# Second stage: squares and turning of gathered rows with stationary matrices in halves of 64 columns

### What does this kernel compute?

```python
x = L0_attn_x                       # (8, 1024, 256), float32
xn = _layernorm(x)
# L0_attn, the linear recurrence, 512 channels with 16 states each:
h = _rmsnorm(xn, norm_w); u = h @ Win + b_in
u = causal depthwise convolution of u, 4 taps, + conv_b
def step(hc, u_t):
    hc = jnp.einsum('bdr,drs->bds', hc, A) + u_t[:, :, None] * Bv[None]
    y = jnp.einsum('bds,ds->bd', hc, Cv)
    return (hc, y)
attn = y @ Wout + b_out + xn
# L0_ffn, 16 routed experts (the top 2 of a softmax) and 2 shared ones:
xe = jnp.einsum('bsd,eod->bseo', xn, Wr) + br
ffn = xn + jnp.einsum('bse,bseo->bso', g_topk, xe) + shared
return x + attn + ffn
```

### What was edited?

The three squares of a group multiply with 64 columns of the stationary matrix at a time, in place of all 128. The turning of the gathered rows is no longer a transpose; it is a product of 64 columns of the rows, held stationary, with the identity as the moved operand, again for both halves. The doubling levels were in halves before and are left as they are, as is `product`.

```diff
+            halves = slice(0, P // 2), slice(P // 2, P)
+
             def turn(h, u):
                 i, q, r = TPB * h + u, u % 2, u % RX
                 pe.wait_ge(s_x[r], 16 * (TPB // RX * h + u // RX + 1))
                 if not isinstance(i, int) or i >= 2:
                     pe.wait_ge(s_XT, i - 1)
                 for k in range(KD):
-                    last = nc.tensor.transpose(psX[q][:, k, :], XE[:, r, k * P:(k + 1) * P], ident[:])
+                    for c in halves:
+                        last = nc.tensor.matmul(psX[q][c, k, :], XE[:, r, k * P + c.start:k * P + c.stop], ident[:], start=True, stop=True)
                 last.then_inc(s_psX, 1)
...
                         for j in range(GB):
                             lhs = Dm[z][:, j, :] if n == 0 else Dsq[z][:, (n - 1) % 2, j, :]
-                            last = nc.tensor.matmul(psA[z][:, j, 0:WIDE], lhs, XR[z][:, j, T - spare(0):T + NST + spare(0)],
-                                                    start=True, stop=True)
+                            for c in halves:
+                                last = nc.tensor.matmul(psA[z][c, j, 0:WIDE], lhs[:, c], XR[z][:, j, T - spare(0):T + NST + spare(0)],
+                                                        start=True, stop=True)
                         last.then_inc(s_sq[z], 1)
```

More of the change, by code:

```diff
@@ L1070, in power @@
                             pe.wait_ge(s_dt[z], (LEVELS - 1) * h + n)
-                        halves = slice(0, P // 2), slice(P // 2, P)
                         for j in range(GB):
```

### What did one profiled run look like?

The page is one execution under the profiler, slowest core; times in us unless marked ns, Lnnn a source line. Parts: engine busy times, 40 slices in busy tenths (PEclk is TensorE's granted clock), DMA queues, the critical chain, the costliest instruction groups (busy, mean ns, idle before and its releaser), DMA issues. The chain is left out here.

```text
span 1101.6 us, 27501 instructions
## 1 busy us (share of the span) xinstructions
PE 946.2 (86%) x7693; PEld 695.5 (63%) x7694; DVE 610.9 (55%) x1883; ACT 472.4 (43%) x1407; POOL 664.3 (60%) x623
## 2 busy tenths in 40 slices
PE   5999989907979798988989895489999997998887
PEld 2554545405767576767667675467777774877775
DVE  5787767637746464646575654044445544555554
ACT  4998989802322222222222221113333331666664
POOL 2387777758564646474747372426665662777775
PEclk9999999958989898989999998569999999999999
DMA  6355454486766666666776768655566640777776
GB/s 219 111 177 176 160 163 162 140 311 139 203 184 174 184 182 183 182 177 178 195 192 179 199 170 193 116 128 135 138 134 165 156 117 29 206 209 208 202 208 178
DMA packets 181346, 188.94 MB, mean 172 GB/s; under 512 B 70100, under 2 KB 151140, under 8 KB 180964
## 3 DMA queue, kind: packets, MB, share of 16 engines
q1 hardware_dynamic: 160356, 129.46, 40.6%
q0 software_dynamic: 19200, 52.45, 19.9%
q10 hardware_dynamic: 1728, 6.29, 1.5%
HBM read 109.49 MB, written 78.65 MB: 171 GB/s over the span
## 5 line engine op out<-in xcount | busy, mean ns | idle before, releaser
L885 POOL DMA_INDIRECT YE<-in_br,EB x144 | 146.3, 1016 | 141.6 <-DMA results<-YE 116.5
L1053 PE MATMUL psYE<-W,XTE 128*128 x576 | 165.2, 411 | 9.8 <-issue 2.9
L271 POOL DMA_INDIRECT rows<-XN,posu x128 | 128.4, 1003 | 44.6 <-issue 39.5
L1582 POOL DMA_INDIRECT G<-results,pos x128 | 123.6, 966 | 39.5 <-issue 38.1
L1613 PE MATMUL psO<-WO,YT 128*128 128x256 f32 x512 | 124.8, 387 | 12.7 <-DVE O L1676 11.0
L1053 PEld LDWEIGHTS psYE<-W,XTE 128*128 128x128 f32 x576 | 101.8, 197 | 41.0 <-issue 30.9
L311 ACT ACTIVATE U<-psU,scale 64x256 f32<-64x256 f32 x256 | 119.9, 468 | 14.5 <-PE psU L375 11.3
L375 PE MATMUL psU<-W,XT 128*128 128x512 f32 x256 | 122.2, 600 | 0.0
L920 ACT ACTIVATE XR<-psA 128x64 f32<-128x64 f32 x96 | 21.4, 223 | 228.1 <-PE psB L1078 221.7
L1613 PEld LDWEIGHTS psO<-WO,YT 128*128 128x128 f32 x512 | 93.2, 192 | 28.5 <-issue 15.8
L875 POOL TENSOR_TENSOR DT<-XR,own 128x512 f32<-128x512 f32 x80 | 84.6, 1057 | 36.1 <-ACT XR L922 35.5
(11 more groups left out here) (185 smaller groups left out, 1727.3 us busy)
## 6 DMA issues: line engine op xcount, KB each, us to landing
XE<-rows SPq DMA_DIRECT2D x144, 128.0 KB, 3.0
results<-YE SPq DMA_DIRECT2D x144, 128.0 KB, 3.5
DL<-stash_d SPq DMA_DIRECT2D x16, 1024.0 KB, 5.7
stash_d<-Dsq SPq DMA_DIRECT2D x48, 256.0 KB, 3.6
W<-in_x SPq DMA_DIRECT2D x16, 512.0 KB, 5.1
partial<-W SPq DMA_DIRECT2D x16, 512.0 KB, 3.4
TM<-responses SPq DMA_DIRECT2D x32, 256.0 KB, 6.5
R<-partial SPq DMA_DIRECT2D x62, 128.0 KB
```

What stands on the lines that cost most here:

```text
L271: nc.gpsimd.indirect_dma_start(out=rows[:, :], out_offset=bass.IndirectOffsetOnAxis(ap=posu[:, g % RN, r, k:k + 1], axis=0), in_=XN[:, g % ...
L885: nc.gpsimd.indirect_dma_start(out=YE[:, i % RY, :], out_offset=None, in_=t["br"], in_offset=bass.IndirectOffsetOnAxis(ap=EB[:, i:i + 1], ...
L1053: last = nc.tensor.matmul(psY[q][:], XTE[:, q, k, :], W[:, k, bass.ds(col, D)], start=(k == 0), stop=(k == KD - 1))
L1582: nc.gpsimd.indirect_dma_start(out=G[:, r, k, :], out_offset=None, in_=results[:, :], in_offset=bass.IndirectOffsetOnAxis(ap=pos[:, k, i:i ...
```

### What were the times without the change?

| what | value |
| --- | --- |
| median of 3 runs | 1100.75 us (1100.07 to 1104.62) |
| the profiled execution | 1103.46 us, span 1101.6 us |
| PE busy over the span | 946.2 us (86%) |
| PEld, weight load | 695.5 us (63%) |
| VectorE, ScalarE, GpSimd busy | 55%, 43%, 60% |
| stretch 435 to 460 us: PE, GpSimd, VectorE busy of 25.00 us | 24.25, 13.48, 12.92 us |
| stretch 410 to 435 us (a change of pass in it): PE busy, granted clock | 19.41 us, 0.86 |
| L1041, turning, PE records | 288 (144 tiles, two blocks each), mean 302 ns |
| L1089, squares, PE records | 384 (192 products), of 64 moved columns each |

### What happened to the run time?

The kernel now needs 0.86% more time.

| what | before | after |
| --- | --- | --- |
| median, runs side by side | 1100.41 us | 1111.55 us |
| ratio of the runs | | 1.0086, 95% interval 1.0057 to 1.0115 |
| the profiled execution, span | 1101.6 us | 1109.2 us |

The kernel became slower by 0.6% to 1.15%, some 9.5 us by the ratio. The prediction said slower and 1122 us: the direction was right, the loss was forecast at more than twice its size.

The account below looks back on a forecast made before the run. The prediction took TensorE to bound the second stage. It added 24 us for level and first pieces and 2 to 5 us for squares, stated as 22 to 29 us in sum, and expected 1122 us, between 1101 and 1136.

Parts of the forecast that it names:

- the term of the levels: In 96 level pieces and 8 first pieces, the product starts 0.23 us later behind the turning: 24 us more.
- The turning takes 0.4 to 0.5 us, and a register read of 0.43 us behind it makes 0.74 us to the product: Level pieces: eight short turning records issue in 0.31 us, register read and waits add 0.43 us; product starts after 0.74 us.
- The level piece gets 0.23 us dearer: Level pieces: turning to product takes 0.74 us in place of 0.51 us, 0.23 us more in each.
- The square pieces cost 0.05 to 0.1 us more: Square pieces: 0.62 + 0.74 us replaces 0.94 + 0.23 us; some 0.05 to 0.1 us more, 48 times, 2 to 5 us.
- The pause between two passes belongs to GpSimd and DMA and stays: Between two passes: the pause is set by GpSimd and DMA, and the change leaves it as it is.
- the prediction's first step: Second stage: TensorE bounds it, busy 24.25 of 25.00 us within a pass, so a piece's TensorE cost goes straight into the time.
- the term of the squares: Square pieces: cheaper squares against a dearer turning and register read, 48 times, 2 to 5 us more in sum.
- the way to the other side: Level pieces: longer turning hides the register read; only square pieces change, 0.32 us saved less 0.27 us: 1093 us. Faster: chance 0.10.

### Why the prediction had the direction right and the size wrong

**The main cause.** The kernel became slower by the turning in the level pieces. There TensorE is busy nearly all the time, and of the 96 pieces the 80 behind the first two of each pass grew from 2.65 us to 2.75 us on average, 7.8 us together. With the turning as a product alone the kernel took 1108.8 us beside 1102.27 us (ratio 1.0054, 1.0028 to 1.0081); with the squares in halves alone it took 1101.74 us beside 1102.27 us (ratio 1.0005, 0.9982 to 1.0028). The two ratios together give 1.006, inside the interval of the whole change, 1.0057 to 1.0115. What made the forecast too large is the term of the levels: 24 us were forecast for them and the first pieces, and the levels took 6.2 us more.

**"The turning takes 0.4 to 0.5 us, and a register read of 0.43 us behind it makes 0.74 us to the product": right in kind.** The distance is 0.78 us. With the register read moved ahead of the piece's matmuls it fell to 0.59 us, the level piece to 2.58 us, and the kernel took 1098.77 us, some 13 us less than the changed one. So the turning's eight records need no more than 0.59 us up to the product, a little above the forecast, and the rest was the read.

**"The level piece gets 0.23 us dearer": this step failed, it was 0.10 us.** The prediction let the turning's records follow each other 39 ns apart and the read and its waits take 0.43 us behind the last of them, so that six records more cost six times 39 ns. Those 39 ns held a wait as well: the level's sixteen records are 29 ns apart (0.46 us), and the rest of the 0.62 us passed before the turning. The read starts earlier, while the level's own records are still at work. The sequencer's instructions at the line of the read, of the kernel before:

```profile
L1048 PEldq TENSOR_LOAD <-TAB x1: 303/303/303, 425.4 to 425.4; - x1
```

And of the kernel after:

```profile
L1051 PEldq TENSOR_LOAD <-TAB x1: 297/297/297, 429.3 to 429.3; - x1
```

The level's last sixteen records began at 425.19 and at 429.00. So the read begins 0.2 us behind them before and 0.3 us after, and the product follows 0.94 us behind the read's start in both (the median of the 96 pieces is 0.94 us in each kernel). At the read's start 10 records ahead of the product had still to begin before (median of the 96) and 12 after. So six records more delayed the read by 0.1 us only, and their own time lies under the 0.94 us. The lengthening of 0.27 us from turning to product was partly taken from in front of it: the turning starts 0.15 us earlier, where the stationary columns no longer change from 64 to 128. With the old turning behind halved squares this 0.15 us is there as well (0.62 us from squares to turning, 0.46 us with the new one). The old turning was also a transpose and the new one is a product; which of the two the 0.15 us belongs to was not tried apart.

In "TensorEngine Tiling (Array Packing)", section "Key Properties", the Trainium skill says that changing the tiling mode drains TensorE. The trace agrees so far as a delay stands at each change, 0.15 us from 64 to 128 columns and 0.3 us from 128 to 64.

**"The square pieces cost 0.05 to 0.1 us more": too low, and yet it made no difference.** The squares themselves gained more than forecast, from 0.94 us to 0.46 us up to the turning. Three things took it back. Product and squares had the same 128 columns before and now differ, which costs 0.3 us (1.06 us from product to squares; 0.75 us with the turning changed alone). The short records no longer let the sequencer run ahead: eight records 118 ns apart had hidden the whole register read, sixteen at 29 ns don't. And ScalarE's copy of the turned rows (XTE) now ends some of TensorE's waits before a product, by the profile 7.2 us in 21 waits for 1.0 us in 2. The pages, before and after:

```profile
L1053 PE MATMUL psYE<-W,XTE 128*128 x576 | 165.2, 411 | 9.8 <-issue 2.9
L1056 PE MATMUL psYE<-W,XTE 128*128 x576 | 166.7, 413 | 22.2 <-ACT XTE L942 7.2
```

Turning to product went from 0.23 us to 0.88 us at the median of the plain square pieces, and the pieces from 1.93 us to 2.40 us. With the read moved ahead they were at 0.60 us and 2.12 us, so in these pieces some 0.28 us was the read's.

**"The pause between two passes belongs to GpSimd and DMA and stays": this step failed too.** It was right on who ends the pause, and wrong that its length stays. What is fixed is its end. From a pass's first finish piece to the next pass's first level (finish and square pieces, then the pause) all passes took 151.3 us together before and 151.5 us after; 152.7 us with the squares in halves alone, 150.1 us with the turning as a product alone, 152.9 us with the register read moved ahead, while TensorE's share of it, without the pauses, lay between 110.3 and 128.4 us. So in this stretch a cost on TensorE does not go into the time, as the prediction's first step had it from a window that holds no change of pass. SyncE issues the same list at nearly the same distances in both kernels (15.51 and 15.44 us in one pass up to the results store that counts), and GpSimd waits for that store before it prepares the next pass. With the stores of the squares left out, and with them two issues ahead of that store, the sum fell to 138.7 us and the kernel took 1087.33 us beside 1100.03 us. So 14.4 us more on TensorE gave 14.2 us less of pauses.

**What the sum became.** Forecast were 24 us in the levels and first pieces and 2 to 5 us in the squares. Measured were 6.2 us in the levels and 0.2 us in the rest of the stage. That the term of the squares was off by so little is luck: TensorE's own cost there was 14.4 us, and the pauses gave it back. In the levels 96 times 0.10 us would be 9.6 us. The 80 pieces behind the first two of each pass took 7.8 us more; the first two of each pass have the longer turning as well and yet took 1.6 us less together, as some of them ran at a higher granted clock: behind the seven pauses the first level piece was at 0.50 to 0.58 in the kernel before, and at 1.00 twice and at 0.50 to 0.60 five times in the kernel after. The rest of the loss, 1.2 us of the span, lies outside these stretches and is not explained.

Three of the prediction's sums do not come out. Its terms make 26 to 29 us; the forecast of 1122 us takes the low end of the stated 22 to 29 us. There are 144 tiles, 96 in the levels and 48 in the rest of a pass, so the eight first pieces stand in the 24 us and once more among the 48 square pieces: 8 times 0.23 us, some 2 us, are counted twice. And the way to the other side, 0.05 us less in each of 48 square pieces, gives 1098 us; for its 1093 us it needs the halves to overlap better by an amount that it doesn't state.

How long the halved squares stay free if SyncE's list gets shorter stays open: with the stores of the squares left out and the squares in halves the kernel took 1083.23 us, no slower than with them whole (1087.33 us), as a pause of 4.4 us on average was still there to absorb them.

### What carries over to other kernels?

Before a cost on the busiest engine is multiplied by its count, look what ends the wait at the end of the stretch. Where another engine's list of issues sets that end, the busiest engine has a reserve in its pause there, and longer and shorter work alike disappear in it. A register read in the middle of TensorE's stream costs what the records still ahead of it don't cover, so in this kernel it was hidden behind records 118 ns apart and not behind records 29 ns apart, and reading ahead of the work paid some 13 us. Smaller stationary tiles are best put where the neighbours in the stream have the same width: here a change of width cost 0.15 to 0.3 us, as much as five to ten records of 29 ns.

### What did the runs show of the hardware?

The read's chain is long: the TENSOR_LOAD itself is some 0.3 us, and 0.94 us pass from its start to the first weight load of the product that uses it (median of the level pieces, in both kernels).

A shorter pause can keep TensorE's clock. The kernel before, windows over one pause and the pieces behind it (us, then busy time of each engine, PEclk, DMA share, GB/s):

```profile
411.70:417.60 5.90, 1.12 (x4) 0.67 (x4) 3.76 (x13) 0.18 (x1) 2.64 (x4) 0.82 0.75 209
417.60:421.80 4.20, 4.15 (x38) 3.29 (x38) 0.89 (x3) 0.74 (x4) 3.25 (x4) 0.50 0.85 241
```

The kernel after, the same place:

```profile
414.40:417.20 2.80, 1.09 (x4) 0.64 (x4) 2.62 (x3) 0.00 (x0) 2.32 (x3) 1.00 0.71 239
417.20:421.70 4.50, 4.24 (x84) 3.38 (x84) 3.83 (x15) 1.15 (x8) 3.81 (x5) 1.00 0.77 218
```

After a pause with 1.12 us of matmuls in 5.90 us the granted clock was 0.50, that is 1.2 GHz, for the next 4.20 us; after one with 1.09 us in 2.80 us it stayed at 1.00, 2.4 GHz. In the first window TensorE started 38 matmuls in 4.20 us, in the second 84 in 4.50 us. So the slower square pieces bought a faster start of some passes. The length of the pause alone does not tell which: in the kernel after, the first level piece ran at 1.00 behind pauses of 2.89 and 3.63 us, and at 0.50 to 0.60 behind the five others, of 3.10 to 4.91 us. The two pieces at 1.00 took 2.76 and 3.02 us, the five others 4.15 to 4.77 us.
